# A decoder of two post-norm layers on one core: earlier loads, norms four and five on ScalarE, the mask as a product, the second logits inside stage five

## The chip, the cores and the metric

One core of a Trainium2 chip runs the whole kernel in one launch. The metric is the time on the device in microseconds (us); lower is better. The profile gives, beside the time, a span from the first to the last instruction.

## The reference, cut to what matters

The input x is 8 batches of 128 tokens of width 256. Six sublayers follow each other, each added to its input and normalized:

```python
x = _layernorm(x + _L0_attn_ref(x, slope_rate, W_qkvu, W_out))       # 1: block attention with decay, 16 heads
x = _layernorm(x + _L0_xattn_ref(ctx, ctx, x, ssm_kernel, D, 8))     # 2: outer products of ctx, convolved over time, times x
x = _layernorm(x + _L0_ffn_ref(x, gate_w, w1, w2, sh_up, sh_down))   # 3: 64 experts, top 6, and a shared expert
x = _layernorm(x + _L1_attn_ref(x, W_Q, W_K, W_V))                   # 4: retention: rotated q, k; decay instead of softmax
x = _layernorm(x + _L1_xattn_ref(x, ctx, mask))                      # 5: attention on ctx with a mask over its 128 rows
x = _layernorm(x + _L1_ffn_ref(x, gate, gate_up, down))              # 6: 32 experts, top 8 cut at 0.8 of the weight
```

`_layernorm` subtracts the mean over the 256 columns and divides by sqrt(variance + 1e-5). Stage five's core is

```python
scores = jnp.einsum('bsd,bmd->bsm', x, ctx) / 16
attn = jax.nn.softmax(jnp.where(mask[:, None, :], scores, -1e30), axis=-1)
```

## The kernel before, in words

Each stage of the program is one sublayer, and each engine has one function per stage (`stage4_dve`, `stage4_pe` and so on), which run one after the other on that engine. The order of the work is written out by hand; engines wait on semaphores that count pieces of work. DVE is VectorE, ACT ScalarE, PE TensorE, POOL GpSimd; SP issues the plain DMAs in its program order, POOL the indirect ones. `chain.link` makes VectorE or GpSimd wait for its own last instruction.

Memory is two arenas, in which later stages reuse the words of earlier ones (`Region`). So a load can only be issued when what lay there has been used.

*Stage two* convolves 16 heads (`convolve`, L569; two units per head, four PSUM banks in turn). VectorE multiplies each unit by x (L641) and reduces it (`fold`, L629). The products that go in are made by GpSimd during stage one, in the order of the heads; heads 0 to 7 lie in the second arena, 8 to 11 at the end of the first, 12 to 15 at its start. `head_done` counts finished heads.

*A norm* (L179 to L228): VectorE adds into one of four buffers R and takes mean and variance, GpSimd computes rstd (`norm_rstd`, L193, two instructions per batch), VectorE applies it (`norm_apply`, L199) into X, TensorE transposes pairs of batches (`norm_transpose`, L205). The sum of batch b waits until batch b-4 has been applied.

*Stages three and six* route tokens to experts. TensorE makes logits (`logits_pe`, L834), ScalarE copies them, VectorE takes the eight largest (`pick_dve`, L861), their numbers (`number_dve`, L867), a mask (`mask_dve`, L872), and from TensorE's counts (`rank_pe`) a place for every token. `places_dve` (L942) and `lists_pe` (L967) turn that into lists of 128 rows per tile, through two buffers. Then comes the loop over tiles, 64 in stage three and 40 in stage six: GpSimd fetches rows by indirect DMA (L999) and sends results (L1005), SP loads weights pair by pair (`load_pair`, L783) into 8 slots, TensorE turns a tile and multiplies it up and down (L1029, L1040, L1048). Stage three also computes the shared expert beside the loop. `round_sp` (L1198) issues the first four pairs of weights as soon as the number of rounds is known. At the end `gather_sp` (L1141) reads every token's six results back, batch by batch, and `norm_all_dve` (L1158) and `gather_pe` (L1147) add and normalize them.

*SP's order around the change* (`stage3_sp`, L1282): at head 16 the tables for the rank and the shared expert's down weights, the rows of X, the tags, then stage five's inputs (`stage5_loads_sp`, L1652: ctx in two layouts, the mask bytes), the expert loop, gathers 0 to 3, stage four's weights and tables (`stage4_loads_sp`, L1506), gathers 4 to 7.

*Stage four*: the weights are split in a high and a low fp16 part (`split_high_act`, L1511; `split_low_dve`, L1515, called between norms). TensorE projects (L1547, L1533), VectorE and GpSimd rotate (L1601, L1628), then per batch: scores, `fade_scores` (L1608), values, norm. The four transposes and their copies (L1588) follow after the last batch. *Stage five* per batch: scores, scale and mask on VectorE (`mask`, L1731), peak, Exp on ScalarE (`weigh`, L1695), transpose, copy, product with ctx, norm. Again transposes come last; then stage six begins with the logits of all eight batches.

## Time and profile before

| What | us |
|---|---|
| median of 3 runs | 604.48 (602.39 to 606.39) |
| the profiled execution, its own time | 602.57 |
| its span, first to last instruction | 600.8 |
| TensorE busy in the span | 453.2 (75%) |
| VectorE busy | 326.6 (54%) |
| GpSimd busy | 315.9 (53%) |
| ScalarE busy | 148.9 (25%) |
| mean granted TensorE clock | 0.885 of full |

All positions below are us from the span's start. A row of a timeline has the start, the duration of the whole group, engine (SPq is SP's queue), line of the kernel, operation, what is written from what is read, the count (x4), and in brackets the idle time of the engine before it and what ended it. A row of a stage window has its ends, its length, the busy us of TensorE's matmuls, its weight loads, VectorE, ScalarE and GpSimd with the number of instructions (x), the granted clock as a share of full, the DMA share and GB/s. Busy shares are averages over stages with different limits.

### The profile page before, as it was taken

The numbers are of one execution on the slowest core, as the hardware profiler recorded it, in microseconds if no ns is written. First come the engines' busy times: TensorE is split into PE (matmuls) and PEld (weight loads), VectorE is DVE, ScalarE is ACT, GpSimd is POOL, SyncE is SP. The second block draws the span as 40 slices with busy tenths as digits, with TensorE's granted clock in tenths as the row PEclk, the third lists the DMA queues.
The fourth block names the chain that finished last, engine by engine and source line by source line (L and its number), as shares of the span: only waits on it lengthen the run. The fifth ranks groups of instructions, "written<-read, shape, count | busy, mean of one in ns | idle before, by whom it ended". The sixth has DMA issues, their size and how long they took to land. (4 is left out here: it accounts for less than half of the span.)

```text
span 600.8 us, 10114 instructions
## 1 busy us (share of the span) xinstructions
PE 453.2 (75%) x3044; PEld 355.0 (59%) x3044; DVE 326.6 (54%) x1052; ACT 148.9 (25%) x384; POOL 315.9 (53%) x369
## 2 busy tenths in 40 slices
PE   3999989963349999999989678966425766677092
PEld 1656744453239888988978465654425655566082
DVE  4547869988603443433344457768683554435153
ACT  5332040012313433333322011233132322222000
POOL 7995620040077777777776034634005777777131
PEclk9999899996559999999989779998556999988588
DMA  8990010021967889888973860001052877664791
GB/s 295 356 350 2 1 52 1 0 90 20 282 166 228 249 252 268 256 261 249 273 245 119 289 214 3 1 0 63 9 165 76 245 231 222 207 204 145 233 318 44
DMA packets 61046, 100.43 MB, mean 167 GB/s; under 512 B 9968, under 2 KB 41680, under 8 KB 60880
## 3 DMA queue, kind: packets, MB, share of 16 engines
q1 hardware_dynamic: 50512, 71.42, 38.9%
q0 software_dynamic: 10496, 28.56, 15.2%
q8 instruction: 18, 0.29, 0.2%
q14 instruction: 20, 0.16, 0.1%
HBM read 75.49 MB, written 24.46 MB: 166 GB/s over the span
## 5 line engine op out<-in xcount | busy, mean ns | idle before, releaser
L999 POOL DMA_INDIRECT arena<-token_rows,arena x104 | 100.9, 970 | 98.9 <-DVE arena L964 65.5
L1005 POOL DMA_INDIRECT e_y_rows<-arena x104 | 102.7, 988 | 33.4 <-issue 29.3
L1040 PE MATMUL bank<-arena 128*88 128x128 f32 (+1 forms) x832 | 114.0, 281 | 0.2
L1040 PEld LDWEIGHTS bank<-arena 128*88 128x88 f32 (+1 forms) x832 | 101.5, 166 | 1.2 <-ACT arena L1071 1.0
L1048 PE MATMUL bank<-arena 88*128 88x256 f32 (+1 forms) x336 | 91.7, 386 | 2.1 <-DVE arena L1122 1.9
L196 POOL TENSOR_SCALAR veps<-mv 128x1 f32<-128x1 f32 x48 | 18.0, 375 | 111.3 <-DVE mv L191 111.2
L1029 PE MATMUL bank<-ident,arena 128*128 128x128 f32 x208 | 42.6, 290 | 41.7 <-DMA arena<-token_rows,arena 41.7
L1071 ACT ACTIVATE arena<-bank 128x256 f32<-128x256 f32 x104 | 40.0, 384 | 133.0 <-PE bank L1029 132.7
L1121 DVE TENSOR_TENSOR arena<-arena 128x1 int32<-128x1 f32 x104 | 16.7, 160 | 91.2 <-PE bank L1048 74.3
L1029 PEld LDWEIGHTS bank<-ident,arena 128*128 128x128 f32 x208 | 29.1, 148 | 56.3 <-issue 25.3
L1048 PEld LDWEIGHTS bank<-arena 88*128 88x128 f32 (+1 forms) x336 | 56.9, 194 | 6.3 <-issue 2.1
L1122 DVE TENSOR_SCALAR arena<-bank,arena 128x256 f32<-128x256 f32 x104 | 49.6, 477 | 0.0
L1155 PE MATMUL bank<-arena,ident 128*128 128x256 f32 x112 | 33.5, 449 | 19.9 <-DVE arena L1164 19.9
L1079 ACT ACTIVATE arena<-bank 88x256 f32<-88x256 f32 (+1 forms) x104 | 35.3, 339 | 53.3 <-PE bank L1040 53.3
L558 POOL TENSOR_TENSOR arena<-arena 128x512 f32<-128x512 f32 x32 | 42.6, 1377 | 10.3 <-PE bank L288 7.1
L1155 PEld LDWEIGHTS bank<-arena,ident 128*128 128x128 f32 x112 | 25.6, 232 | 25.7 <-DVE arena L1164 21.1
L1100 DVE TENSOR_TENSOR arena<-bank,arena 96x128 f32<-96x128 f32 x40 | 11.5, 288 | 51.6 <-ACT arena L1079 42.8
L288 PE MATMUL bank<-arena 128*128 128x512 f32 x48 | 25.3, 670 | 9.2 <-DVE arena L444 9.2
L577 PE MATMUL bank<-arena 128*128 128x512 f32 x64 | 30.5, 594 | 1.6 <-DVE arena L641 1.6
L197 POOL TENSOR_TENSOR rstd<-veps,minus_half 128x1 f32<-128x1 f32 x48 | 27.6, 574 | 4.0
L455 DVE TENSOR_TENSOR arena<-bank,arena 128x512 f32<-128x512 f32 x32 | 19.9, 682 | 17.8 <-PE bank L300 14.8
L1108 DVE SCALAR_TENSOR_TENSOR arena<-arena,iota 128x16 f32<-128x16 f32 x96 | 21.9, 229 | 11.3 <-DMA arena<-token_rows,arena 9.9
(229 smaller groups left out, 710.2 us busy)
## 6 DMA issues: line engine op xcount, KB each, us to landing
arena<-in_up_dram SPq DMA_DIRECT2D x32, 352.0 KB
arena<-in_down_dram SPq DMA_DIRECT2D x32, 352.0 KB
e_y_rows<-acc SPq DMA_DIRECT2D x7, 1024.0 KB, 10.6
arena<-e_y_rows SPq DMA_DIRECT2D x8, 896.0 KB, 11.1
arena<-e_y_rows SPq DMA_DIRECT2D x8, 768.0 KB, 9.8
arena<-in_up_dram SPq DMA_DIRECT2D x16, 384.0 KB
arena<-in_down_dram SPq DMA_DIRECT2D x16, 192.0 KB
arena<-in_filters_dram SPq DMA_DIRECT2D x1, 2048.0 KB, 12.3
```

Source lines behind the costliest of these rows:

```text
L197: pool.tensor_tensor(rstd[:, b:b + 1], veps[:, b:b + 1], minus_half[:, 0:1], ALU.pow).then_inc(done.rstd, 1)
L558: pool.tensor_tensor(products(h)[:, d, :].rearrange("p (b j i) -> p b j i", b=B, j=CJ), rows[:, :, :, None].broadcast_to([P, B, CJ, CJ]), ...
L577: pe.matmul(bank[u % 4][:, :], toep[:, h, 0:P], products(h)[:, d, :], start=not d, stop=True).then_inc(convolved, 1)
L999: pool.indirect_dma_start(out=m.xg[:, x % m.span, :], out_offset=None, in_=rows, in_offset=bass.IndirectOffsetOnAxis(ap=m.list[:, x:x + 1] ...
L1005: pool.indirect_dma_start(out=m.y_rows, out_offset=bass.IndirectOffsetOnAxis(ap=m.home[:, x % SLOTS:x % SLOTS + 1], axis=0), in_=m.y[:, x ...
L1029: mm = pe.transpose(bank[x % 2][:, d * P:(d + 1) * P], m.xg[:, x % m.span, d * P:(d + 1) * P], ident[:, :])
L1040: mm = pe.matmul(bank[2 + x % 2][0:m.im, i * P:(i + 1) * P], m.ring_up[:, x % SLOTS, c0:c0 + m.im], m.xgT[:, x % 2, d, :], start=(d == 0), ...
L1048: mm = pe.matmul(bank[4 + x % 2][:, 0:D], m.hid[0:m.im, x % 2, t * P:(t + 1) * P], m.ring_dn[0:m.im, x % SLOTS, t * D:(t + 1) * D], start= ...
L1071: act.activation(m.xgT[:, x % 2, :, :].rearrange("p d t -> p (d t)"), bank[x % 2][:, 0:DH * P], ACT.Copy).then_inc(m.s["tiles_copied"], 1)
L1079: act.activation(m.act[0:m.im, x % 2, :], bank[2 + x % 2][0:m.im, 0:w], ACT.Silu).then_inc(m.s["silu_done"], 1)
L1122: dve.tensor_scalar(m.y[:, x % SLOTS, :], bank[4 + x % 2][:, 0:D], m.share[:, x % 2, 0:1], None, ALU.mult).then_inc(m.s["y_copied"], 1)
L1155: mm = pe.matmul(bank[2 + b % 4][:, 0:D], ident[:, :], m.back[:, b, k, :], start=False, stop=(k == half - 1))
```

## The change

- Stage two takes the heads in the order 0 to 7, 12 to 15, 8 to 11. Constants for the first routing are made by VectorE after unit 8 of the convolution instead of at the start of stage three.
- SP loads stage five's ctx after 12 heads, and its mask bytes and stage four's weights and tables after 16, ahead of the rows. All eight gathers follow each other. In stage three the second half of the first expert weights waits for the lists.
- The place buffers are four instead of two, in the second arena.
- The low weight parts are all made before the gather's first add.
- Norms four and five: GpSimd makes rstd and -mean x rstd for two batches at once, ScalarE applies them (Identity with scale and bias). Transposes are issued between batches.
- Stage five: x is copied with the scale -1/16, a product of one row of ones and `unseen` adds the mask in PSUM; VectorE takes only the peak, ScalarE's Exp reads PSUM.
- The second logits are issued within stage five, four batches before the last transposes. `number_dve` stands after the mask; constants of stage six are made at the start of stage four.

```diff
+        def norm_rstd_pair(pool, chain, n, p):
+            two = slice(2 * p, 2 * p + 2)
+            pool.wait_ge(done.mv, n.mv + 2 * p + 2)
+            chain.link(pool.tensor_scalar(veps[:, two], mv[:, two, 1], LN_EPS, None, ALU.add))
+            chain.link(pool.tensor_tensor(rstd[:, two], veps[:, two], minus_half[:, 0:2], ALU.pow))
+            chain.link(pool.tensor_scalar(shift[:, two], mv[:, two, 0], -1.0, None, ALU.mult))
+            pool.tensor_tensor(shift[:, two], shift[:, two], rstd[:, two], ALU.mult).then_inc(done.rstd, 2)
+        def norm_shift(act, n, b):
+            act.wait_ge(done.rstd, n.rstd + b // 2 * 2 + 2)
+            act.activation(X[:, b, :], R[:, b % 4, :], ACT.Identity, scale=rstd[:, b:b + 1], bias=shift[:, b:b + 1]
+                           ).then_inc(done.x, 1)
...
+        ORDER = (*range(H - KV_LAST - 4), *range(H - KV_LAST, H), *range(H - KV_LAST - 4, H - KV_LAST))
...
                 if u:
                     fold(u - 1)
+                if u == 8:
+                    early_routing_dve(dve, chain)
...
+        def early_routing_dve(dve, chain):
+            chain.link(dve.memset(onesh[:, :], 1.0))
+            chain.link(dve.memset(e0.tag[:, :, :, :], 0.0))
+            dve.wait_ge(tables3_in, 48)
+            chain.link(dve.tensor_scalar(empty_row[:, :], tokens[:, 0:1], float(T), None, ALU.add))
+            homes_dve(dve, chain, e0)
+            chain.link(dve.memset(e0.sought[:, :, e0.K:8], ABSENT))
+            chain.link(dve.tensor_scalar(e0.id_code[:, :], iota[:, 1:e0.E + 1], float(T), None, ALU.mult))
...
-                self.place = region(name + "_place", [P, 2, P, K], F16)
+                self.place = wide(name + "_place", [P, 4, P, K], F16)
...
             for half in range(2):
+                if half and not m.extra:
+                    sp.wait_ge(m.s["lists"], r * 3 + 3)
                 for pair in range(2):
                     load_pair(sp, m, half, half, pair)
...
+            sp.wait_ge(head_done, H - KV_LAST)
+            stage5_loads_sp(sp)
             sp.wait_ge(head_done, H)
+            sp.dma_start(seen8[:, :], ins["mask"].partition_broadcast(P)).then_inc(ctx_in, 16)
+            stage4_loads_sp(sp)
...
             rows_sp(sp, e0, n2)
             tags_sp(sp, e0)
-            stage5_loads_sp(sp)
             rounds = read_rounds(sp, e0)
             with sp.Fori(0, rounds) as r:
                 round_sp(sp, e0, r)
-            gather_sp(sp, e0, range(4))
-            stage4_loads_sp(sp)
-            gather_sp(sp, e0, range(4, B))
+            gather_sp(sp, e0, range(B))
...
-            norm_all_dve(dve, chain, n3, e0, True, split_low_dve)
+            for c in range(3):
+                split_low_dve(dve, c)
+            norm_all_dve(dve, chain, n3, e0, True)
...
+                if b >= 5 and b % 2:
+                    norm_transpose(pe, n4, (b - 5) // 2)
...
+            for b in range(B):
+                norm_shift(act, n4, b)
+                if b >= 3 and b % 2:
+                    turn(b // 2 - 1)
+            turn(3)
...
+            early_lists_dve(dve, chain, e1)
...
                 if b >= 2:
-                    pe.wait_ge(peak_found, b - 1)
+                    pe.wait_ge(exp_done, b - 1)
...
+                pe.matmul(bank[b % 2][:, 0:P], onef[0:1, 0:1].broadcast_to([1, P]), unseen[0:1, b * P:(b + 1) * P],
+                          start=False, stop=True).then_inc(scores_ready, 1)
...
+                if b < 2:
+                    norm_transpose(pe, n4, 2 + b)
...
+                if b >= 6 and b % 2 == 0:
+                    norm_transpose(pe, n5, (b - 6) // 2)
+            pe.wait_ge(e1.s["gate_in"], e1.before["gate_in"] + 16)
+            norm_transpose(pe, n5, 2)
+            for b in range(4):
+                logits_pe(pe, e1, n5, b)
+            norm_transpose(pe, n5, 3)
+            for b in range(4, B):
+                logits_pe(pe, e1, n5, b)
...
-                chain.link(dve.scalar_tensor_tensor(out=sc5[:, b % 2, :], in0=bank[b % 2][:, 0:P], scalar=-float(D) ** -0.5,
-                                                    in1=unseen[:, b * P:(b + 1) * P], op0=ALU.mult, op1=ALU.add))
-                dve.tensor_reduce(peak[:, b:b + 1], sc5[:, b % 2, :], AX.X, ALU.min).then_inc(peak_found, 1)
+                dve.tensor_reduce(peak[:, b:b + 1], bank[b % 2][:, 0:P], AX.X, ALU.min).then_inc(peak_found, 1)
...
             mask_dve(dve, chain, m)
-            chain.link(dve.tensor_tensor(ids, ids, m.active[:, :, :], ALU.mult))
+            number_dve(dve, chain, m)
+            chain.link(dve.scalar_tensor_tensor(out=ids, in0=m.pick[:, :, :], scalar=1.0, in1=m.active[:, :, :],
+                                                op0=ALU.add, op1=ALU.mult))
```

## Rows read from the trace of the kernel before

**Rows 1.** The page, part 4: the chain that ended last, shares by engine.
```profile
POOL 7%; issue 6%; PE 5%; DVE 4%; DMA 4%; SPq 2%; ACT 0%; POOLq 0%; DVEq 0%; ACTq 0%
```

**Rows 2.** Stage windows of the convolution: engine's busy us, instructions in brackets.
```profile
84.00:108.00 24.00, 24.00 (x57) 10.65 (x56) 24.00 (x42) 2.82 (x4) 2.86 (x1) 1.00 0.00 1
109.00:120.00 11.00, 11.00 (x26) 4.57 (x24) 10.64 (x18) 0.00 (x0) 0.00 (x0) 1.00 0.00 0
```

**Rows 3.** Timelines of VectorE and ScalarE, routing of stage three: start, duration.
```profile
136.93 0.17 DVE L1352 MEMSET onesh<- 128x128 f16 x1
...
138.98 2.07 DVE L865 MAX8 arena<-arena 128x8 f32<-128x64 f32 x8
...
138.07 0.28 ACT L854 ACTIVATE arena<-bank 128x128 f32<-128x128 f32 x1 [0.24 <-PE bank L845]
```

**Rows 4.** Timelines of GpSimd and TensorE, first expert loop.
```profile
164.36 1.14 POOL L999 DMA_INDIRECT arena<-token_rows,arena  x1 [30.52 <-DVE arena L964]
...
187.40 1.00 POOL L1005 DMA_INDIRECT e_y_rows<-arena  x1 [0.30 <-issue]
...
192.55 1.00 POOL L1005 DMA_INDIRECT e_y_rows<-arena  x1 [0.30 <-DVE arena L1122]
...
308.53 0.97 POOL L1005 DMA_INDIRECT e_y_rows<-arena  x1 [0.30 <-DVE arena L1122]
...
329.31 0.97 POOL L1005 DMA_INDIRECT e_y_rows<-arena  x1 [0.30 <-issue]
...
173.35 1.11 PE L1029 MATMUL bank<-ident,arena 128*128 128x128 f32 x4 [11.00 <-DMA arena<-token_rows,arena]
...
303.43 1.11 PE L1048 MATMUL bank<-arena 88*128 88x256 f32 x4 [1.87 <-DVE arena L1122]
```

**Rows 5.** A window and the timelines of gather and norm three.
```profile
346.00:350.00 4.00, 3.75 (x18) 2.95 (x16) 2.43 (x6) 0.00 (x0) 2.18 (x4) 1.00 1.10 346
...
335.43 2.14 SPq L1507 DMA_DIRECT2D arena<-in_w_qkv_dram  x1
...
352.23 0.96 DVE L1164 TENSOR_TENSOR arena<-arena 128x768 f32<-128x768 f32 x1 [3.40 <-DMA arena<-e_y_rows]
...
362.16 0.68 DVE L1519 SCALAR_TENSOR_TENSOR arena<-arena 128x512 f16<-128x512 f32 x1
...
348.29 1.46 PE L1155 MATMUL bank<-arena,ident 128*128 128x256 f32 x6
...
355.46 2.77 PE L1155 MATMUL bank<-arena,ident 128*128 128x256 f32 x6
...
368.66 0.60 PE L1547 MATMUL bank<-xTh,arena 128*128 128x512 f16 x2
```

**Rows 6.** Timelines of VectorE, ScalarE and TensorE, stages four and five.
```profile
391.44 0.38 DVE L202 TENSOR_SCALAR X<-R,mv,rstd 128x256 f32<-128x256 f32 x1
...
392.95 0.38 DVE L202 TENSOR_SCALAR X<-R,mv,rstd 128x256 f32<-128x256 f32 x1
...
407.16 0.28 DVE L1736 SCALAR_TENSOR_TENSOR arena<-bank,arena 128x128 f32<-128x128 f32 x1
...
409.24 0.28 DVE L1736 SCALAR_TENSOR_TENSOR arena<-bank,arena 128x128 f32<-128x128 f32 x1
...
400.19 1.28 ACT L1699 ACT_TABLE_LOAD   x1
...
410.68 1.12 PE L1681 MATMUL bank<-arena 128*128 128x256 f32 x2
```

**Rows 7.** Timelines of TensorE and VectorE, logits and lists of stage six.
```profile
420.44 6.30 PE L840 MATMUL bank<-arena 128*128 128x32 f32 x32
...
449.26 1.29 DVE L946 TENSOR_TENSOR arena<-arena 128x896 f16<-128x896 f16 x2 [0.22 <-PE bank L976]
```

**Rows 8.** The page, part 5: groups of instructions (busy, mean ns, idle before).
```profile
L1071 ACT ACTIVATE arena<-bank 128x256 f32<-128x256 f32 x104 | 40.0, 384 | 133.0 <-PE bank L1029 132.7
...
L197 POOL TENSOR_TENSOR rstd<-veps,minus_half 128x1 f32<-128x1 f32 x48 | 27.6, 574 | 4.0
```

143 lines of the change are left out of this document (65 added, 78 removed).

## The prediction, written before the changed kernel was run

> **What bounds the kernel now.** I read first the chain that ended last, then the stage windows, then each engine's timeline around every edit. By the chain no engine owns the run: GpSimd has the largest share, 7% [rows 1]. So each stage has its own limit, and an edit is worth what its stage's last wait is worth.
>
> *Convolution (83 to 121 us).* TensorE and VectorE both work all the time [rows 2]. A unit is one pass of `convolve` (three TensorE instructions per unit on average, two on VectorE). In the same 24 us TensorE makes 57 instructions, 19 units, and VectorE 42, 21 units. VectorE eats up the four banks that were full at the start, and in the last 11 us it is the one with a little idle time (10.64 busy): the end belongs to TensorE.
>
> *Routing of stage three (137 to 164 us).* VectorE works in one chain: nine small instructions, then the eight maxima at 138.98. ScalarE's last logit copy began at 138.07 and took 0.28, so the last maxima could have run at about 138.4 [rows 3].
>
> *First expert loop (164 to 330 us).* GpSimd issues 16 fetches from 164.36, then rounds of two fetches and two sends, 5.15 us each (187.40 to 192.55), then sends alone; the last begins at 329.31. TensorE got its first rows only at 173.35, 11 us after it asked, and at 303.43 it stands 1.87 us, behind a result of VectorE, which in turn waits for a slot that GpSimd has sent [rows 4]. So TensorE has caught up with GpSimd's queue by then.
>
> *Gather and norm three (332 to 370 us).* The DMA engines are at their limit, 346 GB/s [rows 5]. The stage-four loads are put between gathers four and five (issued from 335.43). VectorE waits 3.40 us for the third pair of batches, until 352.23. TensorE, idle till then, takes 2.77 us for six matmuls that took 1.46 before, and three weight splits stand between VectorE's norms. The projections begin at 368.66 [rows 5].
>
> *Stages four and five (369 to 420 us).* First TensorE alone is the limit. Then VectorE runs without a gap: one batch per 1.51 us in stage four (391.44 to 392.95) and per 2.08 us in stage five (407.16 to 409.24) [rows 6]. The second logits, 32 matmuls, all stand behind the last transposes and take 6.30 us [rows 7].
>
> **The change part by part.** A minus is time saved.
>
> 1. *Routing constants into the convolution at unit 8:* eight instructions from 136.93 to 138.98, less the pad's 0.15: 1.8 us more on VectorE [rows 3]. By the window VectorE gains a tenth of a unit per unit [rows 2], so at unit 8 TensorE is still about three of its four banks ahead; 1.8 us is 1.6 units of VectorE's 1.14. The banks cover most of it, and I estimate a hole of 0.65 us in TensorE's stream. Bounds: 0 (all covered) and 2.5 (1.8 plus a stretch at half clock). I take +1.0, near the estimate. The new head order (12 to 15 before 8 to 11) costs nothing: GpSimd makes all products in stage one, ahead of its first norm.
>
> 2. *The same instructions gone from stage three:* -2.05, from 138.98 back to 136.93, with the copies just ahead of the maxima [rows 3].
>
> 3. *Stage-five inputs loaded at head 12, retention weights and tables at head 16.* Some 2.1 MB leave the queue in front of the expert weights, and half of the weights now wait for the lists. The first pair of rows, issued by about 167 (two fetches of 1.28), landed 6.4 us later, at 173.35; with the backlog gone I expect half of that. SP gets four more issues ahead of the row writes, about 2 us, hidden by the 30 us until GpSimd asks for them. But the loop is paced by GpSimd: 18 fetches and then 23 rounds bring it to 187.40 + 23 x 5.15 = 305.9, two more sends to 308.53, and 16 sends of 1.27 (0.97 and 0.30 of issue) to 328.9; in fact the last send ended at 330.3 [rows 4]. So at most 1.4 us of TensorE's lead is real; I take -0.4, since TensorE must still do the last ten tiles after the slots free. The second half of the weights (1.44 MB, 4 to 5 us at the rate of [rows 5]) is first needed at tile four, some 10 us after TensorE's start: no cost; if it were late, the lead is eaten and the term is 0.
> The Trainium skill ("DMA: Bandwidth & Descriptors", section "Issuing engines are not separate DMA queues") says that transfers of all engines interleave on the same DMA engines. By that rule the fetch need not wait for the backlog to end; by that alone this term would be 0 in place of -0.4. The trace's 6.4 us for the first pair, for lack of a like fetch without a backlog, leaves it open.
>
> 4. *Gather undivided:* 768 + 256 + 64 KB, 1.11 MB at 346 GB/s [rows 5]: -3.2. The three splits (0.68 each, 0.6 from start to start) move ahead of the gather, where VectorE only waits for the first rows; uncovered they would cost 1.8. They leave the chain of norm three: -1.8. The wait of 3.40 us for the third pair nearly goes, and TensorE's idle time with it, so its half-rate batch (2.77 against 1.46) goes: -1.3. Of these 3.1 I take -2.8, since GpSimd's rstd then comes last. Bounds -0.5 and -4.
>
> 5. *Norm four on ScalarE.* VectorE loses one apply per batch (0.38, 0.30 from start to start): over six batches -1.8. At the end the new pair costs more: GpSimd does four instructions where it did two (0.57 for a power of one column [rows 8]; two columns lie between that and twice it) and ScalarE applies two batches in a row, where VectorE had one left: +1.1. Net -0.7. Bounds -1.5 and +1. Whether ScalarE reads 256 columns at 0.384 [rows 8] or VectorE at 0.38 [rows 6] is the same.
> The Trainium skill ("ScalarE: Activation LUTs", section "Rules for kernel authors") advises VectorE for such arithmetic and gives about 0.3 us plus 0.83 ns per element, 0.51 us here, an estimate from that page; four such applies on the path would add 0.5 us to the sum. The trace's 0.384 for the same width decides.
> The second lists' constants go to stage four's start, while VectorE waits for the first product; without that cover about 1.5 us. Nothing is gained in stage six, where they hid behind the logits.
>
> 6. *Mask as a product, norm five on ScalarE.* VectorE loses the mask (0.32 with its link) and the apply (0.30) of its 2.08: 1.46 is left. TensorE gets one more one-row fp32 product (not in the trace: between 0.2 us, one of the 32 narrow logit matmuls, 6.30 / 32 [rows 7], and 0.56, half of the 256-column product at 1.12 [rows 6]; I take 0.25, near the narrow one). With hand-overs I take 1.55 per batch: six batches -3.2, the last two -0.3 each, tail +1.1 as above: -2.7. Bounds: +1 (TensorE becomes the limit) and -4.
>
> 7. *Logits inside stage five:* only 16 of the 32 matmuls are left behind the last transposes: half of 6.30, -3.1 [rows 7]. At full clock it would be -4.4; if the last norm delays all, -2.
>
> 8. *Routing six.* Two small instructions of 0.2 go; `number_dve` only moves, still on VectorE's chain: 0; ScalarE's exp, hidden behind it before, is bare: +0.3; four place buffers end four waits of about 0.22 [rows 7]: -0.8. Together -0.9. In stage three TensorE made the lists without a gap, so nothing there.
>
> Sum: +1.0 - 2.05 - 0.4 - 3.2 - 2.8 - 0.7 - 2.7 - 3.1 - 0.9 = -14.85. The profiled execution took 602.57, so 587.7 for it; it lay 1.9 below the median of the runs shown (604.48), which gives 589.6. I predict **589**.
>
> **The rivals.**
>
> *A. TensorE becomes the limit of stage five.* The granted clock fell there already: at 410.68 two passes took 1.12 [rows 6], and at half clock a batch with the extra product needs about 2.5 us. Seven batches at 2.5 in place of 1.55: +6.7, so 596. For: the clock fell there already. Against: with more work and shorter waits it may not. 0.14.
>
> *B. The pairs stall the norms.* With four R buffers, sum b waits for the apply of b-4. If two columns cost GpSimd double, a pair takes 2.5 us and ScalarE 0.8, against 2.4 us for two batches: 0.9 per pair, three pairs in two norms, +5.4: 594.5. For: mean and variance now wait for the second batch. Against: GpSimd is idle otherwise. 0.08.
>
> *C. ScalarE swaps tables.* The trace has Copy between Exps with a single load of 1.28 us at 400.19 [rows 6], but no Identity. If that needed another set, seven loads in stage five and one before the softmax are 10.3, less 1.6 of slack: +8.7, 598. The Trainium skill ("ScalarE: Activation LUTs", section "Table sets: the hidden batching unit") has Identity in every set, by which no load is added; no row here shows it. 0.04.
>
> *D. Slower than before.* The hole that edit 1 tears in TensorE's stream (unit 12 or 13) drops the granted clock to half and it stays there. TensorE then needs 2.5 us per unit, twice 1.26, for the 18 units left: +22, and 589 becomes 611. It decides when the clock doesn't return although TensorE is busy. Against it: after the stand of 1.87 us at 303.43 the loop still ended in step with GpSimd. 0.03.
>
> *E. It doesn't do what it says:* gathers land sooner, but rstd and TensorE keep norm three where it was and the logits wait for the last norm: steps 4 and 7 give 4 less: 593.5, at the edge of my forecast. 0.06.
>
> **How the numbers follow.** Forecast 0.65, A 0.14, B 0.08, E 0.06, C 0.04, D 0.03. The forecast's own range, by the bounds of steps 1 and 4 to 7, is 583 to 594. Upward the total reaches to A, B and most of C: 597; downward 582 if steps 4, 6 and 7 all reach their far ends in part. About 1% (6 us, below 598.4) is what a measurement can tell from no change. The forecast, B, E, most of A and half of C are faster: 0.88; the rest of A and C and misses of the forecast are the same: 0.09; D is slower: 0.03.
>
> **What would show it.** Maxima of stage three right behind `norm_lo`; first rows at TensorE under 7 us after the first fetch, but the last send only 2 to 3 us earlier against the loop's begin; no load between gathers, the third pair 3 us sooner; projections about 6 us sooner after the first gather; a stage-five period near 1.55 on VectorE; 16 logit matmuls behind the last transposes. Wrong: a convolution over 2 us longer, a period of 2 us or more in stage five, table loads between Exp and Identity, or TensorE waiting for expert weights at tile four.

## The result, and the profile after

The changed kernel takes **601.29 us** (median of 16 runs, 597.77 to 603.54) against 604.58 for the kernel before in the same sessions (16 runs, 600.25 to 608.65): a ratio of 0.9943, 95% interval 0.9924 to 0.9962. I had predicted 589.0, range 582 to 597. The direction is right, the size is not: 3.3 us came of 15.

The profiled execution of the changed kernel took 601.34 us, its span is 599.5. From its page, the busy time of TensorE and the chain that ended last:

```profile
PE 461.6 (77%) x3060; PEld 363.7 (61%) x3060; DVE 319.3 (53%) x1027; ACT 156.5 (26%) x400; POOL 313.1 (52%) x369
...
PE 41%; DVE 16%; POOL 15%; issue 11%; DMA 9%; SPq 3%; ACT 3%; DVEq 0%; POOLq 0%; ACTq 0%
```

TensorE has the largest share of the chain, 41%. The 7% of [rows 1] can't be set against it: the shares of that line add up to 28%, for the chain of the kernel before could be followed back only from the end to 420.6 us, where the second logits begin. How the limits of the earlier stages changed is told by laying the two timelines side by side at points that both kernels have (my subtraction, from the starts and ends of the instructions named):

| stretch | before | after | difference |
|---|---|---|---|
| start of the run to the convolution's first multiplication | 82.87 | 82.19 | -0.68 |
| convolution, to the end of its last fold | 39.04 | 40.12 | +1.08 |
| norm two, to the first maximum of stage three | 17.07 | 15.79 | -1.28 |
| maxima to first fetch | 25.38 | 24.69 | -0.69 |
| first expert loop, first fetch to start of last send | 164.95 | 166.48 | +1.53 |
| last send to first gather issue | 2.76 | 2.77 | 0 |
| gather and norm three, first issue to first projection | 36.59 | 29.95 | -6.64 |
| projections, to the first fade | 16.47 | 16.47 | 0 |
| first fade to first Exp (stage four, norm four) | 16.36 | 16.77 | +0.41 |
| first Exp to last statistics (stage five) | 16.93 | 22.17 | **+5.24** |
| last statistics to first fetch of stage six | 36.03 | 35.44 | -0.59 |
| second loop and the end | 146.35 | 146.66 | +0.31 |

The sum is -1.3, which is the difference of the two spans (the profiled execution of before lay 2.0 us under its median of 604.58, that of after on it). So 9.9 us were gained in places, 0.7 of them in work that the change doesn't touch, and more than half of them was lost in stage five. The first line is that work; it lies between 80.3 and 82.9 in all profiles.

**Stage five.** Windows of both kernels; after the times come the busy time of TensorE (instructions), of its weight loads, of VectorE, ScalarE and GpSimd, then the granted clock, DMA share and GB/s. The changed kernel, first Exp at 395.23:

```profile
392.00:396.00 4.00, 0.92 (x6) 0.68 (x7) 0.27 (x1) 3.70 (x9) 0.00 (x0) 1.00 0.00 0
396.00:400.00 4.00, 4.00 (x17) 3.03 (x16) 1.51 (x6) 1.12 (x5) 0.00 (x0) 0.58 0.02 6
400.00:404.00 4.00, 4.00 (x13) 3.19 (x14) 1.75 (x7) 1.43 (x6) 1.16 (x3) 0.50 0.01 2
404.00:408.00 4.00, 4.00 (x15) 3.15 (x14) 2.45 (x8) 1.80 (x5) 0.19 (x1) 0.50 0.10 33
408.00:412.00 4.00, 4.00 (x15) 3.06 (x14) 1.55 (x6) 1.32 (x4) 1.35 (x4) 0.50 0.19 65
```

The kernel before, first Exp at 401.49:

```profile
403.00:407.00 4.00, 3.10 (x16) 2.37 (x17) 3.39 (x13) 1.49 (x6) 0.79 (x2) 1.00 0.01 4
407.00:411.00 4.00, 2.62 (x14) 1.93 (x14) 3.72 (x14) 1.49 (x6) 1.71 (x4) 0.98 0.22 70
411.00:415.00 4.00, 3.39 (x11) 2.16 (x11) 3.76 (x14) 1.53 (x7) 1.71 (x4) 0.59 0.19 66
415.00:420.00 5.00, 2.64 (x17) 1.85 (x17) 3.99 (x15) 2.02 (x4) 2.57 (x6) 1.00 0.23 78
```

Before, VectorE was the full engine and TensorE had room, even while its clock was at the lower level. After, TensorE is full, VectorE about half, and the granted clock is 0.50 (1.2 of 2.4 GHz) and stays there, although TensorE never pauses. Timeline of the changed kernel: the three waits of TensorE ahead of the fall (the clock is recorded as lowered at 396.67), then one batch.

```profile
390.42 0.66 PE L229 MATMUL bank<-ident,X 128*128 128x128 f32 x4 [1.14 <-ACT X L212]
...
392.62 0.66 PE L229 MATMUL bank<-ident,X 128*128 128x128 f32 x4 [0.68 <-ACT X L212]
395.74 0.33 PE L1713 MATMUL bank<-ident,arena 128*128 128x128 f32 x1 [2.46 <-ACT arena L1746]
...
399.94 0.29 DVE L1795 TENSOR_REDUCE peak<-bank 128x1 f32<-128x128 f32 x1 [0.33 <-PE bank L1706]
400.10 1.06 PE L1719 MATMUL bank<-arena 128*128 128x256 f32 x2
400.95 1.06 PE L1704 MATMUL bank<-arena 128*128 128x128 f32 x4
401.94 0.79 PE L1706 MATMUL bank<-arena,onef 1*128 1x128 f32 x2
402.67 0.47 PE L1713 MATMUL bank<-ident,arena 128*128 128x128 f32 x1
402.77 0.29 DVE L1795 TENSOR_REDUCE peak<-bank 128x1 f32<-128x128 f32 x1 [0.33 <-PE bank L1706]
```

From peak to peak it is 2.83 us, against 2.08 before [rows 6]. The mask product of one row (L1706) keeps TensorE for 0.73 us (401.94 to 402.67); the whole score product of four instructions over 128 rows keeps it for 0.99.

**Behind stage five** the last pair of transposes (L229) waits in TensorE's queue for logits 0 to 3, though ScalarE's applies (L212) were done at 420.28; all 32 logits run at half clock:

```profile
418.47 3.46 PE L871 MATMUL bank<-arena 128*128 128x32 f32 x16
...
419.20 1.08 ACT L212 ACTIVATE X<-R,shift,rstd 128x256 f32<-128x256 f32 x2
...
421.74 1.09 PE L229 MATMUL bank<-ident,X 128*128 128x128 f32 x4
...
422.63 3.46 PE L871 MATMUL bank<-arena 128*128 128x32 f32 x16
```

**Where it gained.** The third pair of the gather comes 3.05 us earlier and the projections 6.67, rows that answer to [rows 5]:

```profile
349.18 0.96 DVE L1194 TENSOR_TENSOR arena<-arena 128x768 f32<-128x768 f32 x1 [0.55 <-DMA arena<-e_y_rows]
...
361.99 0.59 PE L1572 MATMUL bank<-xTh,arena 128*128 128x512 f16 x2
```

**The first loop** starts earlier and doesn't end earlier. Here SyncE's load of the second half of the weights, GpSimd's first fetch, TensorE's first rows and its stand near the end, as in [rows 4]:

```profile
161.92 0.33 SPq L820 DMA_DIRECT2D arena<-in_up_dram  x1
...
162.79 1.14 POOL L1029 DMA_INDIRECT arena<-token_rows,arena  x1 [27.44 <-DVE arena L994]
...
172.11 1.11 PE L1059 MATMUL bank<-ident,arena 128*128 128x128 f32 x4 [11.48 <-DMA arena<-token_rows,arena]
...
303.39 1.10 PE L1078 MATMUL bank<-arena 88*128 88x256 f32 x4 [2.71 <-DVE arena L1152]
```

### The profile page after: what moved, and what is told of

The parts are those of the page before. It is cut to its first block, busy times and chain, and to the rows that moved or that the text cites. A ratio compares the mean times of both kernels' runs of the same rounds, so it can differ in the third digit from the quotient of the medians.

```text
span 599.5 us, 10139 instructions
## 1 busy us (share of the span) xinstructions
PE 461.6 (77%) x3060; PEld 363.7 (61%) x3060; DVE 319.3 (53%) x1027; ACT 156.5 (26%) x400; POOL 313.1 (52%) x369
## 4 chain that ended last, share of the span: by engine, by line
PE 41%; DVE 16%; POOL 15%; issue 11%; DMA 9%; SPq 3%; ACT 3%; DVEq 0%; POOLq 0%; ACTq 0%
PE bank L1070 8%; PE bank L1078 7%; POOL e_y_rows L1035 7%; POOL arena L1029 5%; DMA arena<-e_y_rows 4%; DVE arena L659 3%; DVE acc L650 3%; PE bank L304 3%; SPq L1174 3%; PE bank L1059 2%; DMA e_y_rows<-arena 2%; DMA arena<-token_rows,arena 2%; POOL arena L576 2%; PE bank L1572 2%; PE bank L229 2%
## 5 line engine op out<-in xcount | busy, mean ns | idle before, releaser
L1070 PE MATMUL bank<-arena 128*88 128x128 f32 (+1 forms) x832 | 116.1, 285 | 0.2
L1070 PEld LDWEIGHTS bank<-arena 128*88 128x88 f32 (+1 forms) x832 | 103.7, 169 | 1.2 <-ACT arena L1101 1.0
L1078 PE MATMUL bank<-arena 88*128 88x256 f32 (+1 forms) x336 | 92.9, 390 | 3.0 <-DVE arena L1152 2.7
L1059 PE MATMUL bank<-ident,arena 128*128 128x128 f32 x208 | 43.1, 292 | 39.5 <-DMA arena<-token_rows,arena 39.4
L197 POOL TENSOR_SCALAR veps<-mv 128x1 f32<-128x1 f32 x32 | 13.5, 421 | 87.1 <-DVE mv L192 87.1
L1185 PE MATMUL bank<-arena,ident 128*128 128x256 f32 x112 | 31.8, 431 | 19.6 <-DVE arena L1194 19.6
L1185 PEld LDWEIGHTS bank<-arena,ident 128*128 128x128 f32 x112 | 24.3, 220 | 25.0 <-DVE arena L1194 20.8
L304 PE MATMUL bank<-arena 128*128 128x512 f32 x48 | 24.1, 642 | 11.1 <-DVE arena L460 11.1
L595 PE MATMUL bank<-arena 128*128 128x512 f32 x64 | 30.5, 593 | 1.6 <-DVE arena L659 1.6
L1006 PE MATMUL bank<-arena 128*128 128x40 f16 (+1 forms) x104 | 9.4, 257 | 22.7 <-DVE arena L976 22.7
```

The costliest lines, as they stand in the source:

```text
L304: mm = pe.matmul(dst[:, :], w, xT0[:, d, at], start=(d == 0), stop=(d == DH - 1))
L595: pe.matmul(bank[u % 4][:, :], toep[:, h, 0:P], products(h)[:, d, :], start=not d, stop=True).then_inc(convolved, 1)
L1059: mm = pe.transpose(bank[x % 2][:, d * P:(d + 1) * P], m.xg[:, x % m.span, d * P:(d + 1) * P], ident[:, :])
L1070: mm = pe.matmul(bank[2 + x % 2][0:m.im, i * P:(i + 1) * P], m.ring_up[:, x % SLOTS, c0:c0 + m.im], m.xgT[:, x % 2, d, :], start=(d == 0), ...
L1078: mm = pe.matmul(bank[4 + x % 2][:, 0:D], m.hid[0:m.im, x % 2, t * P:(t + 1) * P], m.ring_dn[0:m.im, x % SLOTS, t * D:(t + 1) * D], start= ...
L1185: mm = pe.matmul(bank[2 + b % 4][:, 0:D], ident[:, :], m.back[:, b, k, :], start=False, stop=(k == half - 1))
```

## The experiments

Sixteen runs. "Exp to stats" is first Exp to the end of the last statistics, "stats to fetch" from there to the first fetch of stage six. Times of one run have no interval; the others are medians of 4 to 6 runs (16 for the changed kernel) with the 95% interval of their ratio to the kernel before on the same chip. The stretches are those of one profiled execution of each kernel.

| kernel | us | ratio | peaks apart | Exp to stats | stats to fetch |
|---|---|---|---|---|---|
| before | 604.58 | 1 | 2.08 | 16.93 | 36.03 |
| changed | 601.29 | 0.9924-0.9962 | 2.83 | 22.17 | 35.44 |
| e1 mask on VectorE | 594.87 | 0.9794-0.9893 | 1.78 | 15.89 | 34.39 |
| e2 wait filled | 593.62 | 0.9750-0.9845 | 1.55 | 14.72 | 35.49 |
| e3 128-row product | 592.48 | 0.9758-0.9845 | 2.35, then 1.44-1.51 | 16.16 | 33.69 |
| e5 early weights | 600.35 | 0.9872-0.9953 | 2.83 | 21.71 | 34.49 |
| e6 = e2+e3+e5 | 592.05 | 0.9751-0.9806 | 1.47 | 13.98 | 34.90 |
| e7 norm four on VectorE | 599.68 | one run | 2.83 | 21.92 | 35.42 |
| e8 = e6, norm five on VectorE | 592.42 | one run | 1.76 | 14.98 | 32.64 |
| e9 row of ones | 598.96 | one run | 2.83 | 21.95 | 34.19 |
| e10 late constants | 600.28 | one run | 2.83 | 21.91 | 35.44 |
| e11 loads between gathers | 603.74 | one run | 2.83 | 20.60 | 34.61 |
| e12 = e8, logits last | 594.06 | one run | 1.77 | 14.98 | 36.07 |
| e13, e17 best | 588.90, 589.43 | 0.9684-0.9757, 0.9713-0.9778 | 1.76 | 14.98 | 32.58, 31.03 |
| e14 best, second wait filled | 590.06 | 0.9725-0.9793 | 1.76 | 14.99 | 30.98 |
| e15 best, late constants | 591.44 | 0.9730-0.9812 | 1.8 | 15.35 | 30.82 |
| e16 best, constants in a gap | 589.47 | 0.9713-0.9782 | 1.76 | 14.99 | 30.69 |

What a stage gains doesn't reach the total whole. From the second first fetch to the end, where no edit reaches, it takes 146.1 to 147.5 us in the nine kernels whose waits ahead of the first Exp are left as they are, and 147.9 to 150.8 in the nine that fill them (e2, e6, e8 and e12 to e17). I don't know why.

**e1: the mask back on VectorE.** TensorE's `scores` ends with the second half of the score product and waits for `peak_found`; ahead of the peak stands

```
+ chain.link(dve.scalar_tensor_tensor(out=sc5[:, b % 2, :], in0=bank[b % 2][:, 0:P], scalar=1.0,
+                                     in1=unseen[:, b * P:(b + 1) * P], op0=ALU.mult, op1=ALU.add))
- pe.matmul(bank[b % 2][:, 0:P], onef[0:1, 0:1].broadcast_to([1, P]), unseen[0:1, b * P:(b + 1) * P], ...)
```

> The changed kernel with the mask of stage five back on VectorE (a scalar_tensor_tensor into a tile of its own ahead of each peak, no product with the mask on TensorE), all else kept. In the changed kernel the peaks of stage five stand 2.83 us apart, TensorE has no gap from 397 to 412 us at a granted clock of 0.50, and from the first Exp to the last batch's statistics it takes 22.2 us. Theory A (the product with the mask is what makes TensorE the limit): TensorE needs 2.83 - 0.72 = 2.1 us a batch even at half clock, the peaks stand 1.6 to 2.1 us apart, the stretch takes 14 to 17.5 us, the kernel 594 to 597 us. Theory B (the clock is lost in the 2.46 us in which TensorE waits for the first Exp, whatever follows): the granted clock is again 0.50 from 396 to 412 us and the peaks stand 2.1 us apart. Theory C (the limit is a chain over the engines, and TensorE's fullness is a by-product): 2.6 us or more apart, the kernel 600 us or more.

Peaks 1.78 us apart, 15.89 us for the stretch, 594.87 us: theory A as far as it goes. But the clock, too, differs: it was 0.50 from 390 to 396 us and came back, 0.90 from 396 to 400 and 1.00 from 400 to 408. So the fall alone doesn't doom the stage here; the clock can return within it. In this execution it fell before the long wait for the first Exp, in the shorter ones of 1.55 and 1.09 us ahead of it.

**e2: the wait filled.**

```
  if b < 2:
+     for i in range((7, 4)[b]):
+         pe.transpose(bank[5][:, 0:P], ident[:, :], ident[:, :])
      norm_transpose(pe, n4, 2 + b)
+ if b == 1:
+     for i in range(16):
+         pe.transpose(bank[5][:, 0:P], ident[:, :], ident[:, :])
```

> The changed kernel with 27 transposes of the identity into a free bank put into TensorE's waits before the first Exp of stage five (7 before the third pair of norm four's transposes, 4 before the last, 16 behind it, about 0.15 us each), which fill its 2.46 us of waiting and the two shorter waits ahead. Theory B (the clock falls because of that wait and the product then holds TensorE full): the granted clock stays 1.00 from 396 us on, the peaks stand 1.6 to 1.9 us apart instead of 2.83, first Exp to last statistics takes 13.5 to 16 us instead of 22.2, the kernel 593 to 596 us. Theory A (the stream of small matmuls with the product in it can't keep the clock up): 0.50 again within some microseconds, 2.83 us apart, 600.5 to 602 us.

Windows of e2, then two of its peaks and the product between them:

```profile
396.00:400.00 4.00, 4.00 (x25) 3.36 (x25) 3.14 (x13) 1.70 (x8) 0.30 (x2) 1.00 0.01 4
400.00:404.00 4.00, 3.89 (x25) 2.94 (x23) 3.18 (x12) 2.74 (x11) 2.17 (x6) 1.00 0.13 43
```
```profile
399.44 0.26 DVE L1800 TENSOR_REDUCE peak<-bank 128x1 f32<-128x128 f32 x1
...
400.17 0.48 PE L1706 MATMUL bank<-arena,onef 1*128 1x128 f32 x2
...
400.98 0.26 DVE L1800 TENSOR_REDUCE peak<-bank 128x1 f32<-128x128 f32 x1
```

With the one-row product kept and only idle time filled, the clock holds at 1.00, the period is 1.55 us and 7.7 us are gained on the changed kernel. Theory B holds in this form: the clock goes in the waits ahead of the first Exp. All eight traces in which they are open (the changed kernel, e1, e3, e5, e7, e9, e10, e11) show it falling in them or within 1.4 us behind the last; none of the nine in which they are filled loses it before the logits. That the long one of 2.46 us alone does it isn't shown: in e1 and e9 the clock had fallen before it began, and e2 fills the shorter ones as well. Each is one execution; the mean granted clocks of the other runs fit, 0.859 to 0.873 in 15 of the 16 of the changed kernel and 0.878 to 0.883 in the four of e2. The period is the forecast's, but not for the forecast's reason: TensorE is busy 4.00 of the first 4 us and VectorE 3.14, so even at full clock TensorE is the limit.

**e3: the mask product over 128 rows.** `onef[0:1, 0:1].broadcast_to([1, P]), unseen[0:1, ...]` becomes `ident[:, :], unseen[:, ...]`.

> The changed kernel with the product of the mask over 128 rows (the identity times the mask rows) instead of over one row (a one times row 0); the same values are added. In the changed kernel the one-row product takes 0.79 us at half clock (0.72 from start to start of what follows) where a 128-row product of the same columns in the same stage takes 1.06 / 2 = 0.53. If a one-row product is dear in itself, the peaks stand 2.83 - 0.2 = 2.6 us apart and the kernel gains 1 to 1.5 us (600). If the few rows at work are also what keeps the clock down, the granted clock returns to 1.00 within the stage and the kernel comes to 593 to 597 us. If only the number of products counts, 2.83 us apart, 601 us.

Two windows of e3 and its product at full clock:

```profile
396.00:400.00 4.00, 4.00 (x20) 3.68 (x20) 2.54 (x9) 1.11 (x6) 0.00 (x0) 0.63 0.01 2
400.00:404.00 4.00, 3.56 (x23) 2.73 (x22) 3.08 (x14) 2.92 (x11) 2.22 (x6) 1.00 0.10 33
```
```profile
401.97 0.39 PE L1706 MATMUL bank<-arena,ident 128*128 128x128 f32 x2
```

The clock falls in the same wait and comes back within two batches, 6.8 us later (392.11 to 398.93), with TensorE as full as before; the product takes 0.39 us where the one-row form takes 0.48 at the same clock. The kernel gains 8.8 us by a product with 128 times the rows. Whether the rows bring the clock back or the shorter product does, these runs don't separate. Nor does the one-row product always keep the clock down: with it and open waits the clock came back after 13.7 us in e11, 17.1 in e5 and 20.5 in e9, late in the stage, and not before its end in the changed kernel, e7 and e10.

**e5: the early weights.** In `round_sp` the lines `if half and not m.extra: sp.wait_ge(m.s["lists"], r * 3 + 3)` go.

> The changed kernel without the wait that holds the second half of stage three's first expert weights (1.44 MB) until the lists are made: they are issued straight behind the first half, from about 151 us on, as in the kernel before. In the changed kernel they are issued at 161.9 to 163.9 us, the first fetch at 162.8, and the fetched rows reach TensorE 9.3 us later (9.0 in the kernel before, where 2 MB of context stood ahead). Theory: the weights took the place of the context in the fetches' way; without the wait the rows reach TensorE 3.5 to 5.5 us after the first fetch, GpSimd's first send waits for nothing (it waited 1.3 us), and the last send goes out 0.7 to 3 us earlier (327.5 +- 1 instead of 329.3), the kernel 598.5 to 600.5 us. Rival: the loop's end is set by the DMA engines' rate (0.9 busy from 285 to 303 us in both kernels) and by TensorE behind it, so the last send stays within 0.3 us of 329.3 and the kernel at 601 us.

The last of the weights goes out at 151.4 us and TensorE's first rows come 4.36 us after the first fetch (161.69), where the changed kernel has 9.32:

```profile
150.57 0.36 SPq L820 DMA_DIRECT2D arena<-in_up_dram  x1
151.38 0.32 SPq L822 DMA_DIRECT2D arena<-in_down_dram  x1
```
```profile
166.05 1.11 PE L1059 MATMUL bank<-ident,arena 128*128 128x128 f32 x4 [6.52 <-DMA arena<-token_rows,arena]
```

So the first part of the theory holds: the weights had taken the context's place ahead of the fetches. What that is worth is little: the loop takes 164.72 us here, and on average 165.3 in the nine kernels with the early weights (164.2 to 167.6) against 166.0 in the eight with the wait (165.1 to 167.8). The difference of 0.7 us is smaller than the spread inside either group, and the medians of 600.35 and 601.29 have overlapping intervals: these runs can't tell it from nothing. From the first of GpSimd's 128 issues to the last are 127 steps of 1.29 us, 163.8, which leaves little to gain. The rest of my theory, a last send 0.7 to 3 us earlier, isn't shown.

**e6 to e9: together, and one thing each.** e6 is e2, e3 and e5 in one. e7 is the changed kernel with `norm_rstd` per batch on GpSimd and `norm_apply(dve, n4, b - 2)` in VectorE's loop, ScalarE left with its four turns; e8 is e6 with the same for norm five (`norm_apply(dve, n5, b - 3)`). e9 is the changed kernel with `one_row[0:1, :]`, a row of ones, for `onef[0:1, 0:1].broadcast_to([1, P])`.

> Three of the edits tried so far together: the mask product over 128 rows, the 27 filling transposes before the first Exp, and the second half of the expert weights without its wait. Alone they brought 592.5, 593.6 and 600.4 us against 601.3 for the changed kernel. If the first two act through the clock alone, they don't add up: the stretch from the first Exp to the last statistics goes from 16.15 (128 rows alone) or 14.72 us (fill alone) to 14.3 to 14.7, all at granted clock 1.00; the early weights give 0.5 to 1.5 us in the loop. Sum: 590 to 591.5 us. If they did add up: 584 us. If the filling stands in somebody's way once the clock is up, 592.5 or more.

> The changed kernel with norm four applied on VectorE again, one reciprocal root per batch on GpSimd, all else kept (one-row product included). From the first fade to the first Exp the kernel before took 16.36 us, the changed one 16.77 to 16.78. If ScalarE's applies cost more than they save, as I now think (0.60 us an apply where I had taken 0.384, and GpSimd's four instructions, 1.7 us, after the last batch), it takes 16.2 to 16.5 here: 0.3 to 0.5 less. If my term of -0.7 was right and something else added 1.1, it takes 17.3 to 17.6. The rest of stage five stays TensorE's at half clock, 2.83 us a batch.

> The kernel with all three edits (e6_combo), with norm five applied on VectorE again and one reciprocal root per batch. At full clock VectorE needs per batch: peak 0.27, reciprocal 0.13, sum 0.48, statistics 0.43 and 0.18, and the apply 0.30 to 0.40: about 1.85 us with hand-overs against about 1.5 in e6_combo. If term 6 was right in kind (VectorE sets the period), the peaks stand 1.8 to 1.9 us apart and first Exp to last statistics takes 16.5 to 17.5 us, 2 us or more above e6_combo; the last apply comes sooner, for no pair is waited for, which gives back up to 1 us. If the chain over the engines sets the period, both are within 0.3 us.

> The changed kernel with the stationary operand of the mask product read from a row of 128 ones instead of one element repeated 128 times; still one row. If the repeated element makes the product dear (0.72 us against 0.53 for 128 rows at half clock), the product falls to 0.53 or less and the peaks stand 2.6 us apart or closer; if having one row does, nothing changes: 2.83 us, granted clock 0.50, 601 us.

e6: e2 and e3 don't add up (13.98 us for the stretch), as is to be expected if both act through the clock. The total, 592.05, is above the range I gave and no better than e3's 592.48: the end behind the second first fetch took 150.4 us here and 147.5 in e3. e7: first fade to first Exp is 16.35 us, 0.42 less than with ScalarE and that of the kernel before (16.36): norm four on ScalarE is a loss. e13 to e17, with the same edit, have 16.35 to 16.36 too. e8: with the apply VectorE sets the period, 1.76 against 1.47, less than the 1.8 to 1.9 expected, and the stretch, 14.98, is well under the 16.5 to 17.5. From the first Exp to the fetch it takes 47.6 us against e6's 48.9: the last apply needn't wait for a pair, and the first sixteen logits ran at full clock here (1.87 us) where e6 had 3.07, which alone makes 1.2. So norm five on ScalarE brings nothing that shows. e9: 2.83 us again, 0.79 us for the product. The repeated element is not the reason for the product's price; one row is.

**e10 and e11: the gains undone.** e10 calls `early_routing_dve` at the start of stage three. e11 puts `stage4_loads_sp` between `gather_sp(range(4))` and `gather_sp(range(4, B))` and the splits back into norm three's loop.

> The changed kernel with the eight routing constants back at the start of stage three, all else kept. Terms 1 and 2 of the prediction: the convolution (first multiplication of VectorE to the end of its last fold, 39.0 us in the kernel before, 40.1 in the changed one and 40.1 to 40.7 in the kernels tried since) takes 39.0 to 39.3 us again, and the first maximum comes 1.8 to 2.1 us later against the end of norm two, so that from the last fold to the first fetch it takes 2.0 us more than the changed kernel's 40.5. Rival: the new order of the heads and not the constants makes the longer convolution, and it stays at 40.1 or more.

> The changed kernel with the retention weights, turning tables and fade table loaded between the fourth and fifth gather again, their splits back among VectorE's norms, all else kept (1.1 MB more in the gather, 1.1 MB less during the convolution). Term 4: from the issue of the first gather to the first projection it took 36.6 us in the kernel before and 29.9 to 30.4 in all kernels with the change; it takes 35.5 to 36.8 here. Rival: part of the 6.7 us came from elsewhere (the place of the second half of the weights, the clock), and it takes 32 to 35.

e11: 36.57 us from the first gather to the projections, as before (36.59), so the 6.6 us of this stretch are this edit. The run took 603.74 us, 2.4 more than the changed kernel's median: its stage five had the clock back early and took 20.60 where that had 22.17. e10: the convolution takes 39.04 us, as expected, yet the run is no slower. Norm two is shorter by as much: from the last fold to its last subtraction 14.55 us, against 15.65 in the changed kernel. The run's gather and norm three took 2 us more than the changed kernel's (31.95; the clock fell at 348.0 for 3.4 us), so the total says little of this edit.

**e12: the logits last.** On e8; the two `norm_transpose` calls stand ahead of all eight `logits_pe`.

> The kernel of e8_norm5_dve (mask product over 128 rows, filled wait, early weights, norm five on VectorE) with all 32 logit matmuls behind the last transposes, as in the kernel before. From the end of the last statistics to the end of the last maximum that kernel took 6.7 us, the kernel before 9.1, the changed kernel 9.5. Term 7 was -3.1. If the interleaving is worth what I took, it takes 8.5 to 10 us here (16 more matmuls behind the last transposes: 1.9 us at full clock, 3.5 at half, less the 0.4 us of waiting). If the clock and not the order decides, 6.5 to 7.5.

From e12, then from e8, the logits behind the last transposes:

```profile
410.73 6.88 PE L871 MATMUL bank<-arena 128*128 128x32 f32 x32
```
```profile
409.15 1.87 PE L871 MATMUL bank<-arena 128*128 128x32 f32 x16
...
412.30 3.46 PE L871 MATMUL bank<-arena 128*128 128x32 f32 x16
```

Statistics to fetch: 36.07 against 32.64. To the end of the last maximum it is 10.1 against 6.7, just above the range expected. The 3.4 us are sixteen more logits behind the last transposes at half clock, the level of all 32 here; at full clock sixteen cost 1.87 (e8's first), so where the clock holds the interleaving would be worth about 1.9 us, an estimate from that row.

**e13 to e17: a version that beats both.** e13 is the change with the 128-row product, norms four and five on VectorE, the early weights, 5 and 16 filling transposes ahead of the first Exp, and 5 and 2 ahead of the last pairs of norm five. e17 is the same kernel again. e14 adds, behind the last `convolve`,

```
+ for i in range(13):
+     pe.transpose(bank[6][:, 0:P], ident[:, :], ident[:, :])
  pe.wait_ge(head_done, H)
```

e15 has the constants at the start of stage three, e16 has six of the eight behind the last fold.

> A version meant to beat both kernels: the change, with the mask product over 128 rows, norms four and five applied on VectorE again, the wait before the first Exp filled (5 transposes before the last pair of norm four, 16 behind it), the early weights, and 5 and 2 filling transposes ahead of the last two pairs of norm five, so that the clock holds through the logits. Against e8_norm5_dve: norm four on VectorE -0.4, logits 4 to 7 at full clock (1.87 us instead of 3.46) up to -1.6. From the first Exp to the second first fetch 57.6 us in the changed kernel, 47.6 in e8, 46.0 to 47.5 here; the kernel 588.5 to 591.5 us. If the logits themselves (32 columns, few rows a second) pull the clock down whatever stands ahead of them, 47.5 and 591.

> e13_best with 13 filling transposes behind TensorE's last convolution product, where it stands 2.15 us until the last fold (about 1.9 us of filling). If the half clock at the start of norm two comes from that wait, the granted clock stays 1.00 there, and from the last fold to the first maximum it takes 15.0 to 15.2 us instead of 16.0 (14.7 to 16.2 in the kernels so far); the kernel 0.5 to 1 us faster than e13 (588.9). If the clock falls for another reason, 15.8 to 16.2 and no gain.

> e13_best with all eight routing constants at the start of stage three, where the kernel before had them. Against e13: convolution -1.08 (39.0 us), last fold to first maximum +0.6 (16.6), by e10. From the first multiplication of the convolution to the first fetch it takes 80.2 us in e10, 80.6 on average in the twelve kernels with the constants in the convolution. If the edit is worth nothing, the two kernels are within 0.5 us; if my terms 1 and 2 hold, this one is 1 us slower.

> e13_best with six of the eight constants right behind the last fold, where VectorE waits 1.04 us for TensorE's first batch of norm two, and the two others in stage three. Convolution 39.0 us; the six take 1.2 us from start to start, so norm two starts at most 0.2 us later; last fold to first maximum 14.6 (norm two at full clock) + 0.2 + 0.4 = 15.2 us. Sum against e13: -1.1 in the convolution and -0.8 behind it, 1.5 to 2 us faster. If VectorE bounds norm two from its first batch on, the 1.2 us come back in full and it is 0.5 to 1 us faster.

> The same kernel as e13_best, for comparison with the three others on the same chip: 588.9 us within 1.5 us; convolution 40.1 us, last fold to first maximum 15.5 to 16.1.

e13 and e17 take 588.9 and 589.4 us, 2.2 to 3.2% under the kernel before and about 12 us under the changed one. The logits' clock is not in hand: e13 had the last sixteen at half clock (3.46 us; 32.58 us to the fetch), e17, the same kernel, took 2.26 us for them and came to 31.03. Where norm two is long, it is TensorE's clock. In the changed kernel its TensorE instructions run at the lower level from the second batch on, after a stand of 2.15 us:

```profile
122.37 0.70 PE L615 MATMUL bank<-X,ident 128*128 128x256 f32 x2 [2.15 <-DVE acc L650]
...
124.80 1.06 PE L615 MATMUL bank<-X,ident 128*128 128x256 f32 x2
```

in e14 they don't, and from last fold to first maximum it takes 14.69 us instead of 16.0 (e13) or 15.79:

```profile
118.42 1.58 PE L611 MATMUL bank<-ident 128*128 128x128 f32 x13
...
122.60 0.60 PE L617 MATMUL bank<-X,ident 128*128 128x256 f32 x2
```

That the filling did it isn't shown. With nothing filled there the clock held through norm two in the kernel before and e10, and in e1, e2 and e6, which took 14.96, 15.09 and 14.69 us; e1 and e2 have the same stand of 2.15 us. Nor is the time better: 590.06 against 589.43 for e17. e15 was meant to show whether the constants in the convolution are worth anything and doesn't: in its profile the clock fell at the convolution's start (0.67 from 84 to 88 us), TensorE set the pace, and the convolution took 40.74 us without the constants in it, as in four kernels that had them (40.6 to 40.7). It is 2 us slower than e17 by the median, with overlapping intervals. e16's place for the constants, expected to bring 1.5 to 2 us, costs and gains nothing that shows; in its profile, too, the clock was low when the convolution began (0.62 from 80 to 84 us).

## Why the prediction was wrong, and where it was right

**The step that failed is 6**, forecast -2.7, measured +5.2. Its count of VectorE's work was about right: with the clock held and the shorter product (e6) the period is 1.47 us, and the count without hand-overs was 1.46. That e2 has the forecast's 1.55 is luck, for there TensorE sets it. With the clock held the stretch takes 14.72 us (e2), 2.2 less than before, near the forecast. What failed is the silent condition that TensorE keeps its clock. I had seen it at half clock in [rows 6], made it rival A, and gave it 0.14 with the words that with more work and shorter waits it may not fall. The waits that matter were not among the batches but ahead of the first Exp, and the change itself made the last of them longer. In the kernel before the scores of the first two batches stand behind the last transposes and shorten it to 1.60 us:

```profile
398.89 0.66 PE L213 MATMUL bank<-ident,X 128*128 128x128 f32 x4 [1.25 <-DVE X L202]
399.38 1.06 PE L1667 MATMUL bank<-arena 128*128 128x128 f32 x8
402.04 0.33 PE L1675 MATMUL bank<-ident,arena 128*128 128x128 f32 x1 [1.60 <-ACT arena L1699]
```

The change issues the transposes between the scores, so that nothing is left to do beside ScalarE's table load, and TensorE stands 2.46 us; it does so too in e7, with norm four on VectorE. The kernel before kept its clock through its waits, lost it from 410.8 to 414.2 and had it back. The product then took the room in which a half-clock TensorE could still keep up. Rival A's mechanism is what happened; its price was low, 2.83 us a batch and not 2.5, because I priced the one-row product at 0.25 us from the narrow logits, and it takes 0.48 at full clock and 0.79 at half (0.73 to the start of what follows). A period of 2 us or more in stage five was on my list of signs that the forecast is wrong, and so it came.

**Step 7**, forecast -3.1, measured +0.4 (-0.6 in the stretch, of which step 8 has -0.95). e12 shows the idea to be worth 3.4 at half clock, about 1.9 at full. In the changed kernel it was given back twice: the logits ran at half clock, 3.46 us for sixteen, and the last transposes stood behind them for 1.5 us (420.28 to 421.74). "If the last norm delays all, -2" had the second, not both.

**Step 5**, forecast -0.7, measured +0.4, and e7 gives the same +0.42 by itself. The term mis-sized is ScalarE's apply: I took 0.384 us from a copy of 256 columns, and the Identity with a scale and a bias per row takes 0.6, two of them 1.09:

```profile
387.88 0.71 POOL L205 TENSOR_TENSOR rstd<-veps,minus_half 128x2 f32<-128x2 f32 x1
...
389.28 1.09 ACT L212 ACTIVATE X<-R,shift,rstd 128x256 f32<-128x256 f32 x2 [1.66 <-POOL shift L207]
```

The Trainium skill ("ScalarE: Activation LUTs", section "What ACT_TABLE_LOAD costs") gives each operand that is a column of values per row about 0.09 us on top of 0.19 us and 0.83 ns an element: an estimate of 0.40 us for the copy and 0.59 for the Identity with two such columns. The trace agrees with both, 0.384 and 0.58 to 0.60; I had used the page's rougher rule, set it aside for the copy's row, and missed this one. Norm five was the same mistake: e8 undoes it and is no slower. GpSimd's power over two columns cost 0.71, not double 0.57, so rival B's price never arose. Rival C is out: a single table load, at 393.93, and Identity between Exps without another. The trace agrees with the rule that I had quoted for it from the Trainium skill ("ScalarE: Activation LUTs", section "Table sets: the hidden batching unit").

**Steps 1 and 2**, forecast -1.05. The convolution's +1.08 and the 1.9 us fewer before the maxima came as forecast (+1.0 and -2.05). I had not seen that norm two can pay 0.6 to 1.3 us in clock behind TensorE's stand at the convolution's end. Whether the edit is to blame for that stays open. The stand was 2.15 us or 1.97; with 2.15 TensorE kept its clock in e1 and e2 and lost it in seven kernels, with 1.97 it kept it in the kernel before, e6 and e10 and lost it in e3, e11, e12, e15 and e16. Net, from the convolution's start to the first maximum, the two steps brought -0.2; the totals of e15 and e17 can't tell them from nothing.

**Step 3**, forecast -0.4, measured +1.5 in the profile. I had costed the weights' new wait at nothing because they are needed late, and overlooked that they go out in the same microsecond as the first fetches and stand in their way as the context had: 9.3 us to the first rows instead of 9.0. That is e5's finding for the first rows; my sign for this step, first rows within 7 us of the first fetch, appears only in kernels with e5's edit. For the length of the loop nothing is shown: the floor is GpSimd's issues, as the prediction said, the 0.7 us between the two groups of kernels can't be told from nothing, and the loop spreads over 3.6 us (164.2 to 167.8). Why a send takes over 5 us to land near 300 us, where the DMA engines are 0.9 busy in both kernels, I didn't try to find out.

**Step 4**, forecast -6.0 in all (-3.2 and -2.8), measured -6.64, and e11 loses the same 6.6: right by its own steps, down to the third pair, 3.05 us sooner, and without the second fall of the clock, which the kernel before had from 352.8 to 359.6 us. **Step 8**, forecast -0.9: -0.95 from the end of the last maxima to the first fetch, right. From the first maximum of stage three to the fetch 0.7 us were gained, where I had expected nothing; 0.5 of it lies in making the lists, where the four place buffers ended VectorE's waits for TensorE.

**A reading that was wrong** is that of [rows 1]. The chain of that page breaks off at 420.6 us, so it doesn't say that no engine owns the run. No term hangs on it, for the terms were read from windows and timelines.

The same ledger gives the account of the miss, in us of the profiled executions: step 6 +7.9 against its forecast, step 7 +3.5, step 3 +1.9, step 5 +1.1, and -0.6 for step 4 and -0.7 between maxima and fetch: 13.1 of the 13.6 between the forecast sum of -14.85 and the measured -1.3; steps 1 and 2 have +0.9 more, the stretches that the change doesn't touch -0.4.

## What to carry to other kernels

A cost read at full clock is a forecast only if the engine keeps the clock: before adding work to TensorE in a stage that begins with waits, work the stage out at half clock too, and if TensorE would then be the limit, fill the waits or leave the work where it was. Look also at what a new order of issue takes away from beside a wait. Price an instruction by a row of its own form (one row or 128, copy or scale and bias), not by one of its width. And when a backlog is cleared from ahead of a transfer, look what the same edit puts in its place.

## What the runs showed of the hardware that I had not expected

- A granted clock of 0.50 could stay although TensorE was fully busy: in the changed kernel it did through 12 us, 400 to 412, in which TensorE was busy without a gap. With the mask product over 128 rows instead of one (e3), busy share alike, it was 1.00 again 6.8 us after its fall. All six kernels with the one-row product and open waits (the changed one, e5, e7, e9, e10, e11) came to 2.83 us a batch; three of them had the clock back 13.7 to 20.5 us after the fall, three not within the stage. Each is one execution.
- A product over one row costs more than one over 128: 0.48 against 0.39 us for two instructions at full clock (e2, e3), 0.79 against 0.64 at half (the changed kernel, e3). Reading the ones from a real row changes nothing (e9).

```profile
397.03 0.64 PE L1706 MATMUL bank<-arena,ident 128*128 128x128 f32 x2
```

- With transposes that nobody reads (0.12 to 0.15 us each) in the waits ahead of stage five the clock held in nine traces of nine, and in none of the eight of the changed kernel and its variants without them; e2 gained 7.7 us by them. They may have a price: from the second gather's first issue to the end it takes 40.7 to 42.6 us in those nine kernels and 39.4 to 40.0 in the other nine, for a reason that these runs don't show. In norm two (e14) their effect isn't shown.
